# Local attention: the score products of a step's maxima units, then their masks, ahead of the step's other products

**Profile.** How to read it: one execution, slowest core, us unless ns; L and a number is a source line. 1 busy time by engine, 2 the same in 40 slices (tenths; PEclk the granted TensorE clock), 3 DMA queues, 4 the chain that set the end, 5 groups by cost and what they waited for, 6 DMA issues and landing times.

```text
span 2207.1 us, 31732 instructions; the slowest of 8 cores (2197.7 to 2207.1 us)
## 1 busy us (share of the span) xinstructions
PE 2007.6 (91%) x10896; PEld 816.0 (37%) x10896; DVE 934.1 (42%) x1320; ACT 927.8 (42%) x1333; POOL 644.3 (29%) x938
## 2 busy tenths in 40 slices
PE   6988889998898888899999999987888999999995
PEld 2432222232343333344444444433333444444442
DVE  1013343413587678322432221785674223434326
ACT  1345567877676556411121120775564111222200
POOL 1021110100264446422131100554464421324203
PEclk9998999999999999999999999999999999999997
DMA  9420010100620200266214420203001993059302
GB/s 208 67 39 1 1 39 1 39 1 1 134 77 15 44 1 1 48 115 107 39 27 77 76 46 1 59 19 58 1 1 21 147 158 59 1 86 153 77 6 77
DMA packets 64873, 117.49 MB, mean 53 GB/s; under 512 B 7356, under 2 KB 9532, under 8 KB 64720
## 3 DMA queue, kind: packets, MB, share of 16 engines
q0 software_dynamic: 46000, 81.80, 23.5%
q1 hardware_dynamic: 18720, 33.65, 4.8%
HBM read 171.70 MB, written 16.78 MB: 85 GB/s over the span
## 4 chain that ended last, share of the span: by engine, by line
PE 76%; ACT 7%; DVE 6%; issue 6%; DMA 2%; POOL 2%; DVEq 0%; SPq 0%; ACTq 0%; POOLq 0%
PE PS L1438 14%; PE PS L1366 13%; PE PS L1368 12%; PE PS L392 5%; PE PS L700 4%; PE PS L372 3%; PE PS L297 3%; PE PS L305 3%; PE PS L924 3%; PE PS L250 3%; PE PS L733 2%; PE PS L244 2%; ACT AR L1268 2%; ACT AR L562 2%; PE PS L1164 2%
## 5 line engine op out<-in xcount | busy, mean ns | idle before, releaser
L1366 PE MATMUL PS<-AR 128*128 128x512 bf16 x1344 | 513.0, 382 | 5.7 <-DVE AR L1493 5.3
L1368 PE MATMUL PS<-AR 128*128 128x512 bf16 x1344 | 512.9, 382 | 0.0
L1493 DVE SCALAR_TENSOR_TENSOR AR<-PS,FBIA,AR 128x512 bf16<-128x512 f32 (+1 forms) x176 | 131.9, 750 | 466.1 <-ACT AR L1464 466.1
L1438 PE MATMUL PS<-AR 128*128 128x512 bf16 (+1 forms) x1408 | 318.8, 380 | 7.5 <-DVE AR L1493 7.5
L562 ACT ACTIVATE AR<-PS 128x1024 bf16<-128x1024 f32 (+1 forms) x320 | 270.1, 904 | 125.9 <-PE PS L372 124.4
L1464 ACT ACTIVATE AR<-PS,FBIA 128x512 bf16<-128x512 f32 (+1 forms) x176 | 120.7, 687 | 472.6 <-PE PS L1368 463.3
L1631 POOL DMA_DIRECT2D AR<-fw1p x172 | 92.6, 545 | 434.2 <-PE PS L1368 389.7
L1268 ACT ACTIVATE AR<-PS 128x1024 bf16<-128x1024 f32 x144 | 143.9, 1000 | 147.1 <-PE PS L1172 146.3
L1438 PEld LDWEIGHTS PS<-AR 128*128 128x128 bf16 (+1 forms) x1408 | 133.9, 97 | 193.8 <-issue 44.7
L1366 PEld LDWEIGHTS PS<-AR 128*128 128x128 bf16 x1344 | 131.8, 98 | 169.1 <-issue 12.3
L1368 PEld LDWEIGHTS PS<-AR 128*128 128x128 bf16 x1344 | 132.1, 98 | 159.6 <-issue 3.2
(11 more groups left out here) (146 smaller groups left out, 2631.8 us busy)
## 6 DMA issues: line engine op xcount, KB each, us to landing
AR<-fw1p POOLq DMA_DIRECT2D x172, 256.0 KB, 4.6
AR<-fw POOLq DMA_DIRECT2D x42, 256.0 KB, 6.0
XT<-xt SPq DMA_DIRECT2D x32, 256.0 KB, 7.6
xin_spill<-XT SPq DMA_DIRECT2D x32, 256.0 KB, 3.8
AR<-rot SPq DMA_DIRECT2D x32, 256.0 KB, 4.3
XT<-xin_spill POOLq DMA_DIRECT2D x32, 256.0 KB, 8.7
out_xt<-XT SPq DMA_DIRECT2D x32, 256.0 KB, 2.8
AR<-wkvT POOLq DMA_DIRECT2D x16, 256.0 KB, 13.7
```

Of the source, the lines that this page charges most:

```text
L1366: pe.matmul(out=bank(e, ch, 0, 512, 0, hcs), lhsT=e.w1(c, 0)[:, dc * 128:dc * 128 + hcs], rhs=e.h2n(ch, dc), start=(dc == 0), stop=(dc == ...
L1368: i = pe.matmul(out=bank(e, 2 + ch, 0, 512, 0, hcs), lhsT=e.w1(c, 1)[:, dc * 128:dc * 128 + hcs], rhs=e.h2n(ch, dc), start=(dc == 0), stop ...
L1438: i = pe.matmul(out=bank(e, 4 + j % 2), lhsT=e.w2(c)[0:HCS[c], j % 8 * 128:j % 8 * 128 + 128], rhs=e.u(c)[0:HCS[c], j // 8 * 512:j // 8 * ...
L1493: dve.scalar_tensor_tensor(out=e.u(c)[0:hcs, ch * 512:(ch + 1) * 512], in0=bank(e, ch, 0, 512, 0, hcs), scalar=e.B1A(l, c)[0:hcs, 0:1], in ...
```

**Starting point.**

| | value |
|---|---|
| median of 3 runs | 2212.63 us (2209.47 to 2309.64) |
| profiled execution | 2208.65 us, span of its slowest core 2207.1 us |
| TensorE busy | 2007.6 us, 91% of the span |
| VectorE / ScalarE / GpSimd busy | 934.1 / 927.8 / 644.3 us |
| TensorE busy in 750 to 800 us (local attention) | 42.74 of 50.00 us, granted clock 1.00 |

**Computes.**

```python
x = layernorm(x + causal_attention(x))            # 16 heads
for l in range(2):                                # inside the second block
    q, k, v = split(shift_token(x) @ wqkv[l], 3)  # 8 heads of 64
    q, k = rotary_xpos(l2norm(q) * qs, l2norm(k) * ksc)
    # local attention: windows of 512 queries see their own and the previous window
    sim = einsum('bhwid,bhwjd->bhwij', 8 * q, look_around(k))
    mask = (i < j) | (i > j + 512) | (j == -1)
    o = softmax(where(mask, -big, sim)) @ look_around(v)
    x = x + o @ wo[l]
    h = layernorm(shift_token(x)) @ w1[l] + b1[l]
    x = x + (a * gelu(g)) @ w2[l] + b2[l]         # a, g = the halves of h
x = layernorm(x + block)
```

**Modification.** The units `max`, `back` and `own` are split into a part for the scores and a part for the masks. In each step both such units, from whichever slot, stand ahead of the step's products: for each its wait for free banks and its scores, then the masks of both. The other units of both slots come next, then `pe_win_pv`. The branch in `pe_maxima` with `cuts` is not reached by these calls. VectorE, ScalarE and GpSimd keep their order.

```diff
@@ -926,44 +926,62 @@
     return i
 
 
-def pe_unit(pe, e, l, u):
+def pe_maxima(pe, e, u, part, first):
+
+
+    kind, a, _, r = u
+    w, hp = WP[a]
+    ti = 4 * w + r
+    bk = unit_bank(NUMBER[u])
+    m0 = r * 128 if kind == "max" else 0
+    n = 4 if (kind, part) == ("own", "scores") else 1
+    for q in range(n):
+        for side in range(2):
+            qs, ks = [t(hp)[side * 64:side * 64 + 64, :] for t in (e.qT, e.kTf)]
+            if part == "masks":
+                lhs = e.IDENT
+                c0, c1, rhs = {"max": (r * 128, r * 128 + 128, e.MTF), "back": (0, 128, e.MTB), "own": (0, 512, e.MOWN)}[kind]
+            elif kind == "own":
+                lhs, rhs = [m[:, (4 * w + q) * 128:(4 * w + q + 1) * 128] for m in (qs, ks)]
+                c0, c1 = q * 128, q * 128 + 128
+            else:
+                lhs = qs[:, ti * 128:(ti + 1) * 128]
+                c0, c1 = 0, r * 128 + 128 if kind == "max" else 512
+                rhs = ks[:, 0:c1] if kind == "max" else ks[:, ti * 128 - 512:ti * 128]
+            if part == "scores" and not first and kind != "own" and c1 > 128:
+                cuts = (0, m0, c1) if m0 > 0 else (0, 128, c1)
+                for a0, a1 in zip(cuts, cuts[1:]):
+                    i = pe.matmul(out=bank(e, bk + side, a0, a1), lhsT=lhs, rhs=rhs[:, a0:a1], start=False, stop=a1 == c1)
+            else:
+                i = pe.matmul(out=bank(e, bk + side, c0, c1), lhsT=lhs, rhs=rhs, start=first and q == 0,
+                              stop=not first and q == n - 1)
+    return i
+
+
+def pe_unit_free(pe, e, l, u):
+
     g = e.g
     kind, a, b, r = u
     j = NUMBER[u]
-    bk = unit_bank(j)
     if unit_before(j) is not None:
         wait_unit(pe, e, l, unit_before(j))
     elif j == 0:
         pe.wait_ge(*g.on("fv_out", l, 15))
     else:
         pe.wait_ge(*g.on("p_log", l, 31))
+    if kind in ("max", "back") and WP[a][1] == 0 and u == max_units(a)[0]:
+        pe.wait_ge(*g.on("p_fin", l, 8 * WP[a][0] + 7))
+
+
+def pe_unit(pe, e, l, u):
+    g = e.g
+    kind, a, b, r = u
+    j = NUMBER[u]
+    bk = unit_bank(j)
+    pe_unit_free(pe, e, l, u)
     if kind in ("max", "back", "own"):
-        w, hp = WP[a]
-        ti = 4 * w + r
-        halves = [(bk + side, e.kTf(hp)[side * 64:side * 64 + 64, :], e.qT(hp)[side * 64:side * 64 + 64, :])
-                  for side in range(2)]
-        if hp == 0 and u == max_units(a)[0]:
-            pe.wait_ge(*g.on("p_fin", l, 8 * w + 7))
-    if kind == "max":
-        for at, ks, qs in halves:
-            pe.matmul(out=bank(e, at, 0, r * 128 + 128), lhsT=qs[:, ti * 128:(ti + 1) * 128],
-                      rhs=ks[:, 0:r * 128 + 128], start=True, stop=False)
-        for at, ks, qs in halves:
-            i = pe.matmul(out=bank(e, at, r * 128, r * 128 + 128), lhsT=e.IDENT, rhs=e.MTF, start=False, stop=True)
-    elif kind == "back":
-        for at, ks, qs in halves:
-            pe.matmul(out=bank(e, at), lhsT=qs[:, ti * 128:(ti + 1) * 128], rhs=ks[:, ti * 128 - 512:ti * 128],
-                      start=True, stop=False)
-        for at, ks, qs in halves:
-            i = pe.matmul(out=bank(e, at, 0, 128), lhsT=e.IDENT, rhs=e.MTB, start=False, stop=True)
-    elif kind == "own":
-        for q in range(4):
-            t = slice((4 * w + q) * 128, (4 * w + q + 1) * 128)
-            for at, ks, qs in halves:
-                pe.matmul(out=bank(e, at, q * 128, q * 128 + 128), lhsT=qs[:, t], rhs=ks[:, t], start=(q == 0),
-                          stop=False)
-        for at, ks, qs in halves:
-            i = pe.matmul(out=bank(e, at), lhsT=e.IDENT, rhs=e.MOWN, start=False, stop=True)
+        pe_maxima(pe, e, u, "scores", True)
+        i = pe_maxima(pe, e, u, "masks", False)
     elif kind == "row":
         pe.wait_ge(*g.on("nm_in", l, a))
         for q in range(4):
@@ -1211,12 +1229,18 @@
 def pe_attention(pe, e, l):
     for s in range(len(FSTEPS)):
         pe_win_scores(pe, e, l, s)
-        for u in UNITS[s][0]:
-            pe_unit(pe, e, l, u)
+        maxima = [u for u in UNITS[s][0] + UNITS[s][1] if u[0] in ("max", "back", "own")]
+        for two in (maxima[0:2], maxima[2:]):
+            for u in two:
+                pe_unit_free(pe, e, l, u)
+                pe_maxima(pe, e, u, "scores", True)
+            for u in two:
+                pe_maxima(pe, e, u, "masks", False).then_inc(*e.g.done("unit_mm", l, NUMBER[u]))
+        for u in UNITS[s][0] + UNITS[s][1]:
+            if u not in maxima:
+                pe_unit(pe, e, l, u)
         if s > 1:
             pe_win_pv(pe, e, l, s - 2)
-        for u in UNITS[s][1]:
-            pe_unit(pe, e, l, u)
     pe_win_pv(pe, e, l, len(FSTEPS) - 2)
     pe_win_pv(pe, e, l, len(FSTEPS) - 1)
 
```

**Outcome.** Run time went up by 2.4%.

| | before | after |
|---|---|---|
| median | 2211.68 us (4 runs) | 2263.8 us (4 runs, 2263.06 to 2264.47) |
| profiled execution, span of its slowest core | 2207.1 us | 2261.8 us |
| ratio after to before | | 1.0241, 95% interval 1.0229 to 1.0253 |
| TensorE's mean granted clock on that core | 0.972 | 0.956 |

The change made the kernel slower by 2.4%.

The account below looks back on a forecast made before the run. TensorE was taken to bound the local attention, with many steps ending on waits for ScalarE. The terms 20 + 8 - 9 = 19 us took 2212.6 to 2231 us; the forecast was 2230 us, range 2208 to 2254.

Parts of the forecast that it names:

- the first term: Local attention: masks and products follow the second unit's wait for the row copy, 0.7 us in 28 windows, 20 us slower.
- the other two: Local attention: 8 us slower from second units waiting for two reductions in a row, 9 us faster from fewer shape changes.
- The way out that the prediction named: Second unit's wait for the row: a shift of ScalarE's work hides it, all saved shape changes count, giving 2200 us.
- 9 us credited for fewer changes of shape and an earlier row of maxima: TensorE's window steps: fewer product shape changes, and an own block whose row is ready sooner, save 9 us.
- 8 us for second units that wait for both reductions: Next steps with two units, four windows a layer: the second waits for both VectorE reductions, about 1 us each, 8 us.
- The price of a change of shape: TensorE: a 512-column pair takes 0.21 us before the same shape, 0.33 us before a mask; a change costs about 0.12 us.
- the 13 us that the prediction set against 30 windows: TensorE in 30 windows: some four shape changes go per window, 13 us, before steps waiting for exponentials were discounted.

**Why the prediction was wrong.**

The direction and the main mechanism were right, the size was not: 2230 us was forecast, at most 2254 us, and 2263.8 us was measured. The forecast was the sum 20 + 8 - 9 = 19 us; the steps of the local attention, each from one exponential on ScalarE to the next, rose by 52.1 us. Of the 33 us that were missed, 16 stand in the first term and 17 in the other two together.

- **The main cause.** A maxima unit is the scores of 128 queries and a mask product, which VectorE reduces to maxima. In 28 steps, 14 windows in each of two layers, the second maxima unit needs banks that ScalarE frees only behind the step's exponential, by copying the row of maxima. TensorE takes its products in the order of the program: in one of these steps the first unit's masks, whose scores it had started at 806.27 us, came only at 808.53 us, behind the second unit's scores. Before the change the first unit's masks and the step's products ran in that wait; now they stand behind it. The wait grew from 8.2 to 22.0 us in a layer, and these 28 steps from 78.9 to 115.0 us, 36.1 of the 52.1 us. Putting only the second unit back behind the products brought the 28 steps to 79.9 us and the kernel to 2223.7 us; changing only these steps in the old kernel cost about 32 us. The way out that the prediction named, that a shift of ScalarE's work would hide the wait, did not come: from the exponential's start to the second unit's scores it took 1.66 us before and after.

- **The term that was mis-sized: 0.7 us for each of the 28 steps, 20 us.** It measured 36.1 us. At full clock it was right: 12 of the 28 steps rose by 0.60 to 0.67 us. The other 16 rose by 1.2 to 2.0 us; in 14 of them the clock fell from 1.00 to between 0.50 and 0.75, and two ran at half clock before as well. The prediction took every duration from a stretch with the granted clock at 1.00 and asked only how much work stands behind the wait, not what TensorE's clock does after it. The same wait of 1.54 us was followed by a clock of 1.00 in one window and by 0.57 in another, where a product took 0.64 us and not 0.38 us.

- **That the clock is a cause and not a sign** is shown by adding work: with the first unit's score products repeated in the wait, as long a wait cost 16.7 us less (2247.1 us), the 28 steps fell from 115.0 to 100.3 us, and the mean granted clock of the cores rose from about 0.956 to 0.972, its value before the change. What was left in those steps, 100.3 - 78.9 = 21.4 us, is nearly all the wait itself and close to the 20 us of the forecast. The Trainium skill says in "TensorE: Matmul & The Clock Gate", section "What's actually happening", that the slow clock is TensorE's default and that activity releases it; the trace agrees, with 0.57 of full clock behind an idle 1.54 us and 1.00 in the stretch behind the same wait once it was filled.

- **A term with the wrong sign: 9 us credited for fewer changes of shape and an earlier row of maxima.** The steps that hold a row unit, the products that turn finished maxima into a row, rose from 65.9 to 76.6 us. The row unit was moved ahead of the step's other products as well, and there it waits for VectorE's last operation on the maxima, 10.4 us in a layer against 8.3 us, with the products now behind that wait; in one such step of each layer the clock falls too, to about 0.72. The prediction saw the earlier own block and not that its row also moved ahead of the work that had covered its wait. With the row units put back behind the products as well as the second unit, these steps took 67.3 us. Gains are there, 10.3 us summed over all the other 84 steps that became shorter, but the rest of those 84 rose by 15.6 us.

- **A term that held in part: 8 us for second units that wait for both reductions.** It was to be 1 us in each of eight steps, four in a layer, where the step behind one of the 28 holds two full-size maxima units again. In one window it was: at full clock its step took 3.22 us and had taken 2.09 us, in both layers. Over the eight it was 2.8 us: six rose by 0.2 to 1.4 us, and the two of a late window fell by 1.1 and 1.2 us, having run at 0.61 of full clock in the kernel before and at 1.00 after. That the reductions follow each other was not the main cause: with the row copied ahead of the exponential, masks still together, the kernel took 2216.9 us.

- **The price of a change of shape held.** In the kernel before, a pair of 512 columns starts its successor after 0.33 us when the shape changes and after 0.21 us when it does not; the kernel after still shows 0.32 us ahead of a mask. The Trainium skill says in "TensorEngine Tiling (Array Packing)", section "Key Properties", that changing the tiling mode drains TensorE; these 0.12 us agree. What fewer such changes paid was not measured alone; the 13 us that the prediction set against 30 windows would be 14 us at four changes of 0.12 us each.

Not settled: how the remaining 8 us divide once the second unit and the row are both back behind the products (2216.8 us). A late window's first two steps, in part at half clock, hold about 4 us of it; why the clock falls there is not shown.

**What to carry to other kernels.**

On an engine that works in order, ask of each reordering which ready work moves behind which wait, and price a wait with the work that covered it until now; all the steps that became shorter here gained 10.3 us together, against 46.8 us lost in the steps where ready work moved behind a wait (36.1 and 10.7 us). Look at who frees the bank: making ScalarE's copy earlier took 47 us off the changed kernel without touching TensorE's order. And where a reordering lengthens TensorE's idle times, read the granted clock behind them, since the loss can be more than half as large again as the wait: 36.1 us here where the wait alone cost 21.4 us.

**What the runs showed of the hardware.**

Repeating work that nobody reads made the kernel faster: 12 added products of 512 columns (more, narrower ones in the first window's queries) in each of 28 waits took the time from 2263.8 to 2247.1 us and TensorE's mean granted clock from 0.956 to 0.972. A wait of 1.54 us can be followed by half clock or not, in the same run and the same kind of step (0.57 against 1.00). That 16 of 28 such steps lost more than the wait, and the same ones in both layers, had not been expected.
